# Value sums on VectorE, a bias matmul, a row of maxima placed by DMA, and two low parts a head on VectorE

### What does this kernel compute?

```python
def attention(h, Wqkv, bqkv, Wproj, bproj):        # 16 heads of 32
    q, k, v = split_heads(h @ Wqkv + bqkv)
    attn = softmax(einsum('blhd,bmhd->bhlm', q, k) * 32 ** -0.5)
    out = einsum('bhlm,bmhd->blhd', attn, v).reshape(B, L, 512)
    return out @ Wproj + bproj

tp = silu(cond) @ Wt + bt                          # shift, scale, gate, twice
x = x + gate_msa * attention(layernorm(x) * (1 + scale_msa) + shift_msa)
x = x + gate_mlp * mlp(...)                        # gelu, 512 -> 2048 -> 512
...                                                # second block: three more products with gelu
```

### Which lines change?

VectorE adds the two halves of the values straight out of the accumulator and takes the reciprocal from it, in place of a copy by ScalarE, an addition on GpSimd and a reciprocal from the copy. The projection's bias enters as a matmul over three 16-bit parts of it, and GpSimd no longer adds gate times bias to the residual. The row of maxima is one matmul into 8 x 128 in place of eight into 1 x 1024; ScalarE copies 8 x 128, and a DMA queued on ScalarE places it as row 96. The row maxima run three steps ahead in place of two. Pair 3's low part goes to VectorE, beside pair 7's.

```diff
-DVE_PAIRS = (7,)
+DVE_PAIRS = (3, 7)
-SM_AHEAD = 2
+SM_AHEAD = 3
 ROW_AT = 8 - SM_AHEAD
...
+            left = rows4[:, R_OUT, :]
+            for k in range(2):
+                then(nc.vector.tensor_copy(bias3[:, k, :], left))
+                then(nc.vector.tensor_tensor(rest[:, k, :], left, bias3[:, k, :], ALU.subtract))
+                left = rest[:, k, :]
+            nc.vector.tensor_copy(bias3[:, 2, :], left).then_inc(bias_done, 1)
...
+            def projection(out, n, chunks):
+                u, g = divmod(n, TG)
+                if chunks[0] == 0:
+                    nc.tensor.matmul(out, t["ones3"][:], bias3[:], start=True, stop=False)
+                for kc in chunks:
+                    for k, (a, w) in enumerate(SPLIT):
+                        mm = nc.tensor.matmul(out, hh[a][u][:, kc, g * P:(g + 1) * P], wa[w][:, U_PROJ, kc, :],
+                                              start=False, stop=(kc == KC - 1 and k == 2))
...
             def row_of_maxima(b, h):
-                for u in range(NT):
-                    for g in range(TG):
-                        i = TG * u + g
-                        mm = nc.tensor.matmul(s_max[(SM_USES * h + GPB) % 2][STACK:STACK + 1, u, g * P:(g + 1) * P],
-                                              neg_max[:, e, i:i + 1], t["ident_row"][:], start=True, stop=True)
-                mm.then_inc(mrow_full, 1)
+                nc.tensor.matmul(s_max[(SM_USES * h + GPB) % 2][0:GPB, 0, 0:P], neg_max[:, e, :], t["ident_row"][:],
+                                 start=True, stop=True).then_inc(mrow_full, 1)
...
             def scores_for_exp(b, h, i):
                 if i == 0:
-                    pe.wait_ge(mrow_done, b * H + h + 2)
+                    pe.wait_ge(mrow_in[h % 2], b * (8 * H) + 16 * (h // 2 + 1))
...
             def use_pair(b, h, r):
                 if r % 4 == 0:
-                    pe.wait_ge(raw_done, b * (2 * H) + 2 * h + r // 4 + 1)
+                    pe.wait_ge(sum_done, b * (2 * H) + 2 * h + r // 4 + 1)
+                    pe.wait_ge(inv_done, b * (2 * H) + 2 * h + r // 4 + 1)
...
-            def empty_pv(b, h, half):
-                act.wait_ge(pv_done, b * (8 * H) + 8 * h + 4 * (half + 1) + RING)
-                act.wait_ge(o_ready, b * (2 * H) + 2 * h + half + 2 * H - 1)
-                nc.scalar.copy(raw[half][:], pv[:, :, 0:VW]).then_inc(raw_done, 1)
             def take_row(b, h):
-                nc.scalar.copy(q_st[h % NST][STACK:STACK + 1, :].rearrange("p (u n) -> p u n", u=NT),
-                               s_max[(SM_USES * h + GPB) % 2][STACK:STACK + 1, :, :]).then_inc(mrow_done, 1)
+                nc.scalar.copy(mrow[h % 2][:], s_max[(SM_USES * h + GPB) % 2][0:GPB, 0, 0:P]).then_inc(mrow_done, 1)
+            def place_row(b, h):
+                act.wait_ge(mrow_done, b * H + h + 2)
+                act.dma_start(q_st[h % NST][STACK:STACK + 1, :].rearrange("p (i n) -> p i n", i=GPB),
+                              mrow[h % 2][:]).then_inc(mrow_in[h % 2], 16)
...
                             if i % 2:
-                                if r == LAG - 1 and h:
-                                    empty_pv(b, h - 1, 1)
-                                if r == LAG + 3:
-                                    empty_pv(b, h, 0)
+                            if i == 2 * ROW_AT + 2 and (h + 1 < H or not last):
+                                place_row(b, h + 1)
...
-            def add_bias(b, n):
-                nc.gpsimd.tensor_tensor(xr[n % 4][:], xr[n % 4][:], gate[:, 1, :], ALU.add).then_inc(x_biased, 1)
             def normalise(b, h, half):
-                pool.wait_ge(raw_done, b * (2 * H) + n + 2)
-                nc.gpsimd.tensor_tensor(o_sum[half][:], raw[half][:, :, HD:2 * HD], raw[half][:, :, 0:HD],
-                                        ALU.add).then_inc(sum_done, 1)
...
-                        if r == 1 and h:
-                            normalise(b, h - 1, 0)
-                        if r == 5 and h:
+                        if r == 4 and h:
                             normalise(b, h - 1, 1)
+                        if r == 7:
+                            normalise(b, h, 0)
...
-            def inverse_sum(b, h, half):
-                nc.vector.reciprocal(inv_l[half][:], raw[half][:, :, VW - 1]).then_inc(inv_done, 1)
+            def take_pv(b, h, half):
+                dve.wait_ge(pv_done, b * (8 * H) + 8 * h + 4 * (half + 1) + RING)
+                dve.wait_ge(o_ready, b * (2 * H) + 2 * h + half + 2 * H - 1)
+                nc.vector.tensor_reduce(o_sum[half][:], pv[:, :, 0:2 * HD].rearrange("p g (s d) -> p g d s", s=2),
+                                        AX_X, ALU.add).then_inc(sum_done, 1)
+                nc.vector.reciprocal(inv_l[half][:], pv[:, :, VW - 1]).then_inc(inv_done, 1)
...
                             take_max(b, *step)
                         if r == 0 and h:
                             low_part(b, h - 1, 7)
-                            inverse_sum(b, h - 1, 0)
-                        if r == 4 and h:
-                            inverse_sum(b, h - 1, 1)
+                        if r == 4:
+                            low_part(b, h, 3)
+                        if r == LAG - 1 and h:
+                            take_pv(b, h - 1, 1)
+                        if r == LAG + 3:
+                            take_pv(b, h, 0)
```

More of the change, by code:

```diff
@@ L29 @@
 AX_XY = mybir.AxisListType.XY
+AX_X = mybir.AxisListType.X
 ALU = mybir.AluOpType
@@ L103, in prologue @@
     bv4 = sb("bv4", [P, KC, NB], F32)
+    bias3 = sb("bias3", [NB, 3, D], BF16)
+    rest = sb("bias_rest", [NB, 2, D], F32)
     p_bv = ctx.enter_context(nc.psum_tensor("p_bv", [P, D], F32))
@@ L120, in prologue @@
     bv_ready = sem("bv_ready")
+    bias_done = sem("bias_done")
+    bias_out = sem("bias_out")
     turns = [("ada", u) for u in range(3)] + [("att", u) for u in range(N_ATT_UNITS)] + \
@@ L147, in _ @@
                 sp.dma_start(t["xt"][u][:], dram["x"][NT + u]).then_inc(x_landed, 16)
+            sp.wait_ge(bias_done, 1)
+            sp.dma_start(dram["bias3"][1:NB + 1], bias3[:]).then_inc(bias_out, 16)
+            sp.dma_start(dram["bias3"][0:1], bias3[0:1]).then_inc(bias_out, 16)
             sp.wait_ge(gate_read, 4)
@@ L154, in _ @@
             sp.wait_ge(gates_out, 8 * 16)
+            sp.wait_ge(bias_out, 2 * 16)
             sp.wait_ge(x_landed, 16 * NT)
@@ L248, in _ @@
             nc.vector.tensor_copy(t["mask"][:], mask_u8[:])
+            nc.vector.memset(t["ones3"][:], 1.0)
             then(nc.vector.tensor_tensor(rows4[:, R_OUT + 2, :], rows4[:, R_OUT + 2, :], rows4[:, R_BWD, :], ALU.add))
@@ L306, in attention @@
     neg_max = sb("neg_max", [P, 2, GPB], BF16)
-    raw = [sb(f"raw{i}", [P, TG, VW], F32) for i in range(2)]
+    mrow = [sb(f"mrow{i}", [GPB, P], F16) for i in range(2)]
+    bias3 = sb("bias3_att", [3, D], BF16)
     o_sum = [sb(f"o_sum{i}", [P, TG, HD], F32) for i in range(2)]
@@ L310, in attention @@
     o_rows = sb("o_rows", [P, GPB, D], F32)
-    gate = sb("gate_att", [P, 2, D], F32)
+    gate = sb("gate_att", [P, D], F32)
     gated = [sb(f"gated{i}", [P, D], F32) for i in range(2)]
@@ L375, in attention @@
     mrow_done = sem("mrow_done")
+    mrow_in = [sem(f"mrow_in{i}") for i in range(2)]
     st_full = sem("st_full")
@@ L380, in attention @@
     pv_done = sem("pv_done")
-    raw_done = sem("raw_done")
     inv_done = sem("inv_done")
@@ L386, in attention @@
     xr_in = [sem(f"xr_in{i}") for i in range(4)]
-    x_biased = sem("x_biased")
     x1_ready = sem("x1_ready")
@@ L463, in load_gate @@
             def load_gate(b):
-                sp.dma_start(gate[:], dram["gates"][0, bass.ds(b, 1)].rearrange("b k n -> (b k n)")
+                sp.dma_start(gate[:], dram["gates"][0, bass.ds(b, 1), 0].rearrange("b n -> (b n)")
                              .partition_broadcast(P)).then_inc(gate_in, 16)
+                sp.dma_start(bias3[:], dram["bias3"][bass.ds(b, 1)].rearrange("b k n -> (b k) n")).then_inc(gate_in, 16)
             def window(b, last):
@@ L552, in rows_product @@
                 return mm
+            def projection(out, n, chunks):
[6 more added lines that the diff above has]
+                                              start=False, stop=(kc == KC - 1 and k == 2))
+                return mm
             def dense_piece(b, h, r):
@@ L576, in dense_piece @@
                         pe.wait_ge(bg_lo, b * NSP + sp_at["o", task[1] // TG, 3] + 1 + LO_SEED)
-                    mm = rows_product(out[:], task[1], U_PROJ, slice(0, D), range(2 * part, 2 * part + 2))
+                    if task[1] == 0 and part == 0:
+                        pe.wait_ge(gate_in, b * 32 + 32)
+                    mm = projection(out[:], task[1], range(2 * part, 2 * part + 2))
                 elif kind == "qk":
@@ L713, in _ @@
                         pe.wait_ge(wk_free, g + 1)
-                    rows_product(work(g), TG * u + g, U_PROJ, slice(0, D), range(KC)).then_inc(wk_full, 1)
```

(57 more changed lines are left out.)

### Where does the old version spend its time?

How to read it: one execution, slowest core, us unless ns; L and a number is a source line. 1 busy time by engine, 2 the same in 40 slices (tenths; PEclk the granted TensorE clock), 3 DMA queues, 4 the chain that set the end, 5 groups by cost and what they waited for, 6 DMA issues and landing times. The chain is left out here.

```text
span 2901.7 us, 53094 instructions
## 1 busy us (share of the span) xinstructions
PE 2679.8 (92%) x19992; PEld 1419.3 (49%) x19992; DVE 1651.9 (57%) x2337; ACT 1084.8 (37%) x1855; POOL 1312.8 (45%) x968
## 2 busy tenths in 40 slices
PE   8788899889988999987759999999999999999997
PEld 6444556445554556544434444444444444444443
DVE  1237677667757677667547465544554456533654
ACT  1125666566655666556624112111121112211111
POOL 0108888788869798999940031001210012100310
PEclk7789999999989999999879999999999999999999
DMA  7012100220022100221034100100011000010001
GB/s 263 2 37 94 29 24 24 84 59 24 24 70 61 31 24 24 76 60 29 7 137 148 71 8 8 66 1 1 8 37 37 1 8 8 30 38 0 8 8 66
DMA packets 48840, 125.60 MB, mean 43 GB/s; under 512 B 9224, under 2 KB 9352, under 8 KB 43164
## 3 DMA queue, kind: packets, MB, share of 16 engines
q1 hardware_dynamic: 48576, 122.02, 13.1%
HBM read 75.70 MB, written 21.05 MB: 33 GB/s over the span
## 5 line engine op out<-in xcount | busy, mean ns | idle before, releaser
L886 POOL TENSOR_TENSOR p_lo<-p 128x1024 f16<-128x1024 f32 x448 | 875.2, 1973 | 228.3 <-ACT p L789 227.8
L963 DVE TENSOR_REDUCE neg_max<-s_max 128x1 bf16<-128x1024 f32 x512 | 615.3, 1218 | 208.3 <-PE s_max L600 205.7
L789 ACT ACTIVATE p<-s_exp 128x512 f32<-128x512 f32 x1024 | 557.0, 597 | 356.8 <-PE s_exp L621 347.7
L1273 ACT ACTIVATE fr<-hid,cols 128x512 f32<-128x512 f32 x256 | 175.9, 687 | 966.8 <-PE hid L1223 964.9
L1324 POOL TENSOR_TENSOR frstd<-fvar_eps,minus_half 128x4 f32<-128x4 f32 x25 | 25.5, 1022 | 1074.3 <-DVE fvar_eps L1386 1074.3
L1356 DVE CAST a_hi<-fr 128x512 f16<-128x512 f32 x256 | 123.2, 481 | 566.6 <-ACT fr L1273 561.6
L1223 PE MATMUL hid<-fh_hi,wf_hi 128*128 128x512 f16 x1024 | 389.1, 380 | 6.6 <-DVE fh_lo L1358 6.6
L1223 PE MATMUL hid<-fh_lo,wf_hi 128*128 128x512 bf16 x1024 | 389.1, 380 | 0.0
L1223 PE MATMUL hid<-fh_hi,wf_lo 128*128 128x512 f16 x1024 | 389.0, 380 | 0.0
L1238 PE MATMUL acc<-wf_hi,a_hi 128*128 128x512 f16 x1024 | 388.1, 379 | 0.0
L1238 PE MATMUL acc<-wf_lo,a_hi 128*128 128x512 bf16 x1024 | 388.1, 379 | 0.0
(11 more groups left out here) (160 smaller groups left out, 3383.8 us busy)
## 6 DMA issues: line engine op xcount, KB each, us to landing
stage<-in_ada SPq DMA_DIRECT2D x12, 1024.0 KB, 5.7
xr<-in_x SPq DMA_DIRECT2D x40, 256.0 KB, 4.6
x_dram<-xr SPq DMA_DIRECT2D x40, 256.0 KB, 2.4
fx<-x_dram SPq DMA_DIRECT2D x10, 1024.0 KB, 4.8
fgates<-in_w SPq DMA_DIRECT2D x10, 1024.0 KB, 4.9
xt<-in_x SPq DMA_DIRECT2D x8, 1024.0 KB, 8.9
q_st<-qk_hi SPq DMA_DIRECT2D x128, 64.0 KB, 2.0
k_st<-qk_hi SPq DMA_DIRECT2D x128, 64.0 KB, 2.0
```

What stands on the lines that cost most here:

```text
L789: nc.scalar.activation(p32[r % RING][:, i % 2, :], s_exp[i % 2][:], ACT.Exp, scale=SCALE).then_inc(exp_done, 1)
L886: nc.gpsimd.tensor_tensor(p_lo[r % RING][:].rearrange("p c n -> p (c n)"), flat, flat.bitcast(BF16)[:, 1::2], ALU.subtract).then_inc(lo_po ...
L963: nc.vector.tensor_reduce(neg_max[:, e, i:i + 1], s_max[(SM_USES * h + i) % 2][:], AX_XY, ALU.max, negate=True).then_inc(sm_free, 1)
L1273: nc.scalar.activation(r32[n % 4][:], src, func, bias=bias, scale=scale).then_inc(r32_full, 1)
```

### How long did it take before?

| | before |
|---|---|
| median time | 2902.78 us (2901.36 to 2907.33, 3 runs) |
| profiled execution: its own time, its span | 2903.49 us, 2901.7 us |
| mean granted clock of TensorE | 0.956 |
| busy: PE, DVE | 2679.8 us (92%), 1651.9 us (57%) |
| busy: ACT, POOL | 1084.8 us (37%), 1312.8 us (45%) |

### Did it help?

Change in run time: -0.79%.

| | before | after |
|---|---|---|
| median time, same chip | 2902.12 us | 2881.39 us |
| ratio, 95% interval | | 0.9921 [0.9903, 0.9939] |
| profiled execution's span | 2901.7 us | 2879.8 us |
| mean granted clock of TensorE | 0.956 | 0.960 |

A forecast was written before the change was run, and what follows sets the result against it. In the attention windows TensorE's stream was taken to mostly set the order, GpSimd in the last window. From 2902.8 us, 87 removed, 12 for bias matmuls and 40 for a stall added gave 2868 us, range 2828 to 2906.

The forecast's parts named there:

- The row of maxima: Attention windows, TensorE: seven of eight row matmuls go, 32 us, and waiting for the row's copy falls by about 20 us.
- bias matmuls: Added on TensorE: 40 matmuls of 512 columns for the projection's bias, costing some 12 us.
- second low part on VectorE: VectorE gets another low part of 1.82 us a head, taken as hidden, so no cost in the sum.
- relief of GpSimd: Attention windows: GpSimd loses a low part a head, value sums and bias adds; about 35 of 42.4 us waiting come back.
- the new stall: Dense heads: VectorE empties the accumulator behind a row maximum, stalling TensorE 1.0 us in each of about 40 heads, 40 us.

### Why was the prediction right, and where its sum was off?

Windows and heads count from 0; "dense heads" are heads 4 to 15 of the first three windows, which carry dense work.

- **The main cause of the gain: TensorE hardly waits for GpSimd any more.** The forecast said that GpSimd bounds the last window, busy 116.2 of 120 us, and that taking a low part, the value sums and the bias adds off it would give back 35 us. TensorE's wait for GpSimd's low parts fell from 42.4 to 7.3 us, by that amount. Heads 4 to 14 of the last window fell from 175.2 to 150.1 us, 25 us. Little of it is the clock, 0.95 before and 1.00 after on average there: heads 7, 10 and 13 had a clock of 1.00 before, took 15.85 us each, and take 13.8 us now. Each half of the relief was needed: with the value sums alone put back on GpSimd these eleven heads took 165.1 us, with the low part alone put back 159.6 us. Heads 0 to 3 of all windows fell by 21 us more (348.7 to 327.8 us), 19 us of it in head 3. TensorE's waits for GpSimd fell there from 16.0 us to none; with the bias adds alone put back 7.0 us of them returned, with the value sums or the low part alone none, so which part gave back the rest is not shown. In the whole time the bias gave nothing: with the adds back on GpSimd and the bias matmuls, which the forecast priced at 12 us, gone, the time was the same (2883.19 us, ratio to before 0.9925 against 0.9921).
- **The main cause of what was given back: the accumulator is freed behind a row maximum.** The forecast expected VectorE's sum to wait for the maximum in front of it and TensorE to stall 1.0 us in some 40 heads with dense work, 40 us in all. The trace shows the stall (0.89 us in the head read: a maximum from 823.51 us, the sum from 824.64, TensorE from 825.29), and 47.4 us of such waits in all. With the sum moved ahead of the maximum, and nothing else changed, the wait was gone, the dense heads fell from 709.8 to 687.6 us and the time to 2856.28 us. The ratio to the kernel before went from 0.9921 to 0.9838, so the stall cost 24 us. The mechanism was right, the size too large: other waits took the place of some, and in the last window, where 11.6 us of them lay in ten heads, nothing was gained. The Trainium skill, "PSUM — Partial Sum Buffer", section "Engine vs sequencer instructions", says that VectorE's queue is strictly first in, first out. The trace agrees: the sum began as the maximum ended.
- **The row of maxima was over-sized.** The forecast counted 7/8 of 36.4 us of matmuls, 32 us, and 20 us of waiting, 52 us. But the eight matmuls overlapped: together they took 0.61 us a head, and the one that is left takes 0.22 us, so the matmuls fell by 23 us, to 13.1. The wait fell by 16 us, from 30.4 to 14.7. With the row alone undone the kernel took 2917.98 us, ratio 1.005, 37 us more. Even that is not all gain over the kernel before. In two steady dense heads TensorE waits 0.8 us a head for the undone row's copy and 0.3 us for the small one, but nothing before, where a dense piece stood between the row and the scores that wait for it. Running the maxima three steps ahead moved the row to a step without one; no run undid that alone.
- **The step that failed: the second low part on VectorE was taken as hidden.** It is in steady dense heads, which take 20.58 us with one and 20.59 us with two. But in heads 0 and 4 of a window VectorE also splits eight transposed chunks: in one head 4 it was busy 18.6 of 22.8 us and TensorE's transposes waited 4.0 us for it. With the low part back on GpSimd the same head took 20.2 us, and they waited 2.5 us. About as much of the difference, 1.3 us, is TensorE's busy time at a lower granted clock, 0.93 against 1.00; what lowered it is not shown. In sum that run took 2872.0 us, ratio 0.9879, so the second low part cost 12 us net: it gave 9.5 us in the last window and lost 22 us in heads 0 and 4.
- **A term that the sum lacked:** the first row is placed by a DMA before any exponential, and TensorE waited 2.1 us for it:

```profile
223.74 1.03 PE L647 MATMUL s_exp<-q_st,k_st 97*128 97x512 f16 x2 [2.10 <-DMA q_st<-mrow]
```

The first head began at 223.7 us; with the row copied directly it began at 220.3 us, some 3 us earlier. Among the kernels with the DMA that start lay anywhere from 221.9 to 230.2 us, so the size is rough.

The prediction's sum was 2868 us and the time 2881 us. The two larger mechanisms, relief of GpSimd and the new stall, came as forecast. That the total came within 13 us is in part luck: a stall that cost less than forecast met a row that was worth less and a low part that was not free, and the range, 78 us wide, also held the time of no change. The single runs don't add up to the whole exactly, since each was made against the changed kernel, where other waits lie.

Open: which engine now sets the 13.8 us heads of the last window. Over ten of them VectorE is busy 132.7 of 138 us and GpSimd without idle time by a rough reading. With the sum ahead of the maximum TensorE no longer waited for VectorE's reciprocal there but 11.9 us for GpSimd's low parts, and the heads still took 13.8 us.

### What carries over to other kernels?

When an operation moves to another engine, count not only its length but what stands ahead of it in that engine's order: a sum of 0.6 us behind a maximum of 1.2 us stalled TensorE by 0.9 us a head, and moving it ahead of the maximum took that away. Read the relief of a loaded engine stage by stage, since one more low part was a gain in one stage and a loss in another, and the average busy share (57% of VectorE before) shows neither.

### What did the runs show of the hardware?

VectorE's low part (a subtraction of two operands in SBUF, 128 x 1024) has no fixed length. The instructions that write the low parts in the changed kernel, shortest, median and longest in ns:

```profile
L895 POOL TENSOR_TENSOR p_lo<-p x384: 1885/1894/2946, 225.6 to 1427.7; 128x1024 f16<-128x1024 f32 x192
L978 DVE TENSOR_TENSOR p_lo<-p x128: 1215/1390/2990, 234.6 to 1424.7; 128x1024 f16<-128x1024 f32 x128
```

By their start and end times, each of VectorE's 128 ran beside a low part on GpSimd for some of its time; it took 1.2 us at its shortest and 3.0 us at its longest. Of GpSimd's 384, the 243 that met no low part on VectorE took 1.885 to 1.899 us; the 141 that met one took up to 2.9 us. With the value sums back on GpSimd VectorE's mean in the last window rose to 2.48 us. The row maxima, which read PSUM, stayed at 1.21 to 1.22 us in every group read. The Trainium skill, "SBUF — State Buffer", section "SBUF: two separate sides", states that a VectorE operation with two SBUF inputs and a GpSimd operation that reads SBUF take a shared port pair in turn, and that the loser blocks for the whole instruction. The spread here agrees in kind; no run separated the port from other causes.
